# A convolution and gated-MLP kernel: the transposes of the middle x on VectorE in 32-row pieces, and x loaded in place

**Trace summary.** The page is one execution under the profiler, slowest core; times in us unless marked ns, Lnnn a source line. Parts: engine busy times, 40 slices in busy tenths (PEclk is TensorE's granted clock), DMA queues, the critical chain, the costliest instruction groups (busy, mean ns, idle before and its releaser), DMA issues.

```text
span 1047.3 us, 14112 instructions
## 1 busy us (share of the span) xinstructions
PE 1020.5 (97%) x4725; PEld 844.8 (81%) x4725; DVE 537.9 (51%) x735; ACT 412.3 (39%) x611; POOL 68.7 (7%) x103
## 2 busy tenths in 40 slices
PE   5799999999999999999999999999999999999997
PEld 4787888888888888888888888888888888888885
DVE  6675553745446463555537454464645545364333
ACT  4565332643325432453326432354324533253221
POOL 8211000001000100000000000000000000000000
PEclk8899999999999999999999999999999999999999
DMA  7452200032002210032000320022100320000001
GB/s 216 139 141 48 46 16 1 37 70 54 0 0 61 59 40 0 0 90 56 14 0 25 76 59 0 0 60 61 40 0 0 89 56 15 0 15 26 1 1 43
DMA packets 88642, 43.33 MB, mean 41 GB/s; under 512 B 69516, under 2 KB 76488, under 8 KB 87592
## 3 DMA queue, kind: packets, MB, share of 16 engines
q1 hardware_dynamic: 88616, 43.01, 16.3%
HBM read 34.50 MB, written 8.47 MB: 41 GB/s over the span
## 4 chain that ended last, share of the span: by engine, by line
PE 94%; DVE 2%; POOL 2%; ACT 1%; issue 1%; DMA 0%; POOLq 0%; SPq 0%; DVEq 0%; ACTq 0%
PE ring L1551 18%; PE ring L1550 18%; PE ring L1549 18%; PE ring L1618 8%; PE down L1550 8%; PE down L1551 8%; PE down L1549 8%; PE td L1551 2%; PE td L1550 2%; PE td L1549 2%; PE ring L1582 1%; PE down L1673 1%; PE down L1523 1%; DMA stage<-in_L_cond_A_down 0%; PE td L1502 0%
## 5 line engine op out<-in xcount | busy, mean ns | idle before, releaser
L1551 PE MATMUL ring<-xT_hi,wgs_lo 128*128 128x512 f32 x704 | 276.4, 393 | 0.0
L1549 PE MATMUL ring<-xT_hi,wgs_hi 128*128 128x512 f32 x704 | 275.6, 391 | 0.7 <-DVE silu L1359 0.7
L1550 PE MATMUL ring<-xT_lo,wgs_hi 128*128 128x512 f32 x704 | 275.1, 391 | 0.0
L1359 DVE TENSOR_TENSOR silu<-silu,ring 128x512 f32<-128x512 f32 (+1 forms) x88 | 60.4, 687 | 255.9 <-PE ring L1618 250.9
L992 ACT CAST act_hi<-silu 128x512 fp32r<-128x512 f32 (+1 forms) x88 | 54.6, 621 | 257.5 <-DVE silu L1359 257.5
L1549 PEld LDWEIGHTS ring<-xT_hi,wgs_hi 128*128 128x128 f32 x704 | 132.3, 188 | 29.3 <-DVE silu L1359 1.1
L1550 PEld LDWEIGHTS ring<-xT_lo,wgs_hi 128*128 128x128 f32 x704 | 132.2, 188 | 28.4
L1551 PEld LDWEIGHTS ring<-xT_hi,wgs_lo 128*128 128x128 f32 x704 | 132.2, 188 | 27.8
L1549 PE MATMUL down<-wds_hi,act_hi 128*128 128x512 f32 (+1 forms) x352 | 137.6, 391 | 0.0
L1551 PE MATMUL down<-wds_hi,act_lo 128*128 128x512 f32 (+1 forms) x352 | 137.4, 390 | 0.0
L1550 PE MATMUL down<-wds_lo,act_hi 128*128 128x512 f32 (+1 forms) x352 | 137.4, 390 | 0.0
(11 more groups left out here) (203 smaller groups left out, 1155.1 us busy)
## 6 DMA issues: line engine op xcount, KB each, us to landing
toep<-kernel_rows SPq DMA_DIRECT2D x32, 256.0 KB, 3.3
x_quads<-in_x SPq DMA_DIRECT2D x448, 16.0 KB, 1.7
x_in<-in_x SPq DMA_DIRECT2D x28, 256.0 KB, 2.7
out_x<-resid SPq DMA_DIRECT2D x7, 1024.0 KB, 4.4
stage<-in_L_cond_W_gate SPq DMA_DIRECT2D x10, 256.0 KB, 3.1
stage<-in_L_cond_W_up SPq DMA_DIRECT2D x10, 256.0 KB, 3.4
stage<-in_L_cond_W_down SPq DMA_DIRECT2D x10, 256.0 KB, 4.1
resid<-in_x SPq DMA_DIRECT2D x1, 1024.0 KB, 8.0
```

The source lines that it names most:

```text
L1359: dve.tensor_tensor(silu, silu, self.bank(t, ("u", fc))[0:features(fc)[1], 0:tok], ALU.mult)\
L1549: pe.matmul(out, lh, rh, start=start, stop=False)
L1550: pe.matmul(out, lh, rl, start=False, stop=False)
L1551: return pe.matmul(out, ll, rh, start=False, stop=stop)
```

**Timings so far.**

- time, median of 3 runs: 1049.07 us (1046.78 to 1050.06)
- profiled execution, its time / its span: 1049.05 us / 1047.3 us
- PE busy: 1020.5 us (97%), 4725 matmuls
- PEld busy: 844.8 us (81%)
- DVE busy: 537.9 us (51%), 735 instructions
- ACT busy: 412.3 us (39%), 611 instructions
- POOL busy: 68.7 us (7%)
- TensorE's granted clock, mean: 0.991

**Computes.**

```python
mask = (jnp.arange(Lq) < length[:, None]).astype(u.dtype)
u_m = u * mask[:, None, :]
...
y = jnp.fft.irfft(u_f * k_f, n=n)[..., :Lq]
y = y + u_m * D[:, None]
return y * mask[:, None, :]
...
gate = lora_add(jnp.einsum('bnh,fh->bnf', x, W_gate), x, A_gate, B_gate)
up = lora_add(jnp.einsum('bnh,fh->bnf', x, W_up), x, A_up, B_up)
act = jax.nn.silu(gate) * up
down = lora_add(jnp.einsum('bnf,hf->bnh', act, W_down), act, A_down, B_down)
...
x = x + _L0_cond_ref(x, itok_B_8_3872, ...)
x = x + _L1_cond_ref(x, W_gate, ..., itok_B_2_6, 0)
```

**Patch.** For the seven tiles in the loop:

- A new step `Y` follows `D`: VectorE transposes `x_mid` of a channel in 16 instructions, each a 32-row by 4x32-column set of 32x32 blocks put at its transposed place, into a new tile `xT`. The step `X` then has nothing on TensorE: ScalarE and VectorE split `xT` into `xT_hi` and `xT_lo` in two halves of two channels. The first tile still goes the old way.
- `X` leaves the ring of banks, so no `C` takes two slots any more.
- TensorE's order at the end of a tile: all down products of block 9, then half of those of block 10, then `lora_in`, the first weights, the other half.
- The `x_in` tile goes: after the copy of `x_mid` to `resid`, one 1 MB transfer loads the next tile's x into `x_mid`, and `D` adds onto it.
- The `toep` tile goes: the Toeplitz rows land in `tl`, and the low part is made in place. A load into a slot of it waits for the convolution that used the slot, where it waited for the split before.

```diff
         before_toep = -(-nc.sbuf_base // 32) * 32
-        self.toep = sb("toep", [P, max(self.nx, 2), L])
-        self.g_fac = nc.alloc_sbuf_tensor_at(f"g_fac_{groups}", [P, H, 2 * NA], F32, offset=before_toep)
+        if not stacked:
+            self.toep = sb("toep", [P, max(self.nx, 2), L])
+            self.g_fac = nc.alloc_sbuf_tensor_at(f"g_fac_{groups}", [P, H, 2 * NA], F32, offset=before_toep)
 
...
             if stacked:
+                self.g_fac = pp("g_fac", [P, H, 2 * NA])
                 self.zeros = pp("zeros", [H, PAD])
...
         self.silu = sb("silu", [P, tok])
-        self.x_in = sb("x_in", [P, self.nx, L])
+        if stacked:
+            self.xT = sb("xT", [P, KC, tok])
+        else:
+            self.x_in = sb("x_in", [P, self.nx, L])
         self.u_mask = sb("u_mask", [P, self.nx, L])
...
         self.tl = zoned("tl", [P, self.nx, L], 3)
+        if stacked:
+            self.toep = self.tl[:, :, :].bitcast(F32)
 
...
 
-        self.ssm_at = {3 + k: [("Q", k)] * (stacked and k < ht) + [(s, k - 1) for s in "CD" if k > 0] +
+        self.ssm_at = {3 + k: [("Q", k)] * (stacked and k < ht) + [(s, k - 1) for s in ("CDY" if stacked else "CD") if k > 0] +
                        [(s, k) for s in "UT" if k < ht] for k in range(ht + 1)}
...
         whole = [u for fc in range(1, FC) for u in gate_up[fc] + [k for k in self.ssm_at.get(fc, []) if k[0] in kinds]] + \
-            turned + lora
+            (turned if not stacked else []) + lora
 
...
 
+        def load_next(t):
+
+            sp.wait_ge(sem("resid_ready"), t + 1)
+            sp.dma_start(self.x_mid[:, :, :], self.x[:, bass.ds(sp.snap((t + 1) * ht), ht), :]).then_inc(sem("x_loaded"), 16)
+
         def load_x(t, j):
...
 
+            sp.wait_ge(sem("toep_ready"), h - nx + 1)
             head = self.x[:, bass.ds(at, 1), :].rearrange("(i q) o (k c l) -> c i q (o k) l", q=Q, c=QUADS, l=Q)
...
             h, s = t * ht + j, j % nx
-            if not (isinstance(h, int) and h < nx):
+            if quads:
+                load_quads(h, s, at)
+            if isinstance(h, int) and h >= nx and self.stacked:
+
+                sp.wait_ge(sem("ring_full"), self.use(-1, ("C", j - nx)) + 1)
+            elif self.stacked and quads:
+
+                sp.wait_ge(sem("x_ready"), h - nx + 1)
+            elif not (isinstance(h, int) and h < nx):
 
                 sp.wait_ge(sem("toep_ready"), h - nx + 1)
 
             sp.dma_start(self.toep[:, s, :], bass.AP(self.kernel_dram, at * KROW + PAD - (P - 1), [[1, P], [1, L]]))\
                 .then_inc(sem(f"toep_loaded{s}"), 16)
-            if quads:
-                load_quads(h, s, at)
 
...
                         load_toep(t + 1, j, at, True)
-                        load_x(t + 1, j)
+                        if j == nx - 1:
+                            load_next(t)
                     else:
...
                 act.copy(self.th[:, s, :], self.toep[:, s, :]).then_inc(sem("toep_hi"), 1)
+            elif kind == "X" and self.quads(at):
+                half = slice(j * B, (j + ht // 2) * B)
+                act.wait_ge(sem("x_turned"), ht * at + j + ht // 2)
+                act.copy(self.xT_hi[:, :, half], self.xT[:, :, half]).then_inc(sem("x_hi"), ht // 2)
             elif kind == "X":
...
                     act.copy(self.low_hi[2][:, c, :], self.low_f[2][:, :]).then_inc(sem("td_hi"), 1)
+
+        def act_high(t, fc):
+
+            rows = features(fc)[1]
+            act.wait_ge(sem("ring_free"), self.use(t, ("u", fc)) + 1)
+            act.copy(self.act_hi[0:rows, fc % 2, :], self.silu[0:rows, :]).then_inc(sem("act_hi"), 1)
 
...
 
-                act.wait_ge(sem("ring_free"), self.use(t, ("u", fc)) + 1)
-                act.copy(self.act_hi[0:rows, fc % 2, :], self.silu[0:rows, :]).then_inc(sem("act_hi"), 1)
+                if last or not self.stacked or fc < FC - 1:
+                    act_high(t, fc)
                 if fc == 2:
...
                 return
-            for j in range(ht):
-                ssm(t + 1, t, ("X", j))
+            if self.stacked:
+                act.wait_ge(sem("ring_full"), self.use(t, ("u", FC - 1)) + 1)
+                ssm(t + 1, t, ("X", 0))
+                act_high(t, FC - 1)
+                ssm(t + 1, t, ("X", ht // 2))
+            else:
+                for j in range(ht):
+                    ssm(t + 1, t, ("X", j))
 
...
                                   ALU.subtract).then_inc(sem("toep_ready"), 1)
+            elif kind == "Y":
+                dve.wait_ge(sem("x_ready"), h + 1)
+                source = self.x_mid[:, j, :].rearrange("p (k c l) -> p k c l", k=KC, l=Q)
+                target = self.xT[:, :, j * B:(j + 1) * B].rearrange("p k (i l) -> p k i l", l=Q)
+                for i in range(QUADS):
+                    for c in range(QUADS):
+                        last = dve.transpose(target[c * Q:(c + 1) * Q, :, i, :], source[i * Q:(i + 1) * Q, :, c, :])
+                last.then_inc(sem("x_turned"), 1)
+            elif kind == "D" and self.quads(at):
+                key = ("C", j)
+                bank = self.bank(at, key)
+                dve.wait_ge(sem("x_loaded"), 16 * (at + 1))
+                dve.wait_ge(sem("ring_full"), self.use(at, key) + 1)
+                masked_y = self.xT[:, :, j * B:(j + 1) * B]
+                dve.tensor_tensor(masked_y, bank[:, :].rearrange("p (k b) -> p k b", k=KC),
+                                  self.len_mask[:, :].rearrange("p (k b) -> p k b", k=KC), ALU.mult)\
+                    .then_inc(sem("ring_free"), self.use_size(at, key))
+                dve.wait_ge(sem("ring_free"), self.use(at, key) + 1)
+                x_mid = self.x_mid[:, j, :].rearrange("p (k b) -> p k b", k=KC)
+                dve.tensor_tensor(x_mid, x_mid, masked_y, ALU.add).then_inc(sem("x_ready"), 1)
             elif kind == "D":
...
                 dve.tensor_tensor(self.x_mid[:, j, :], self.x_mid[:, j, :], x_in, ALU.add).then_inc(sem("x_ready"), 1)
+            elif kind == "X" and self.quads(at):
+                half = slice(j * B, (j + ht // 2) * B)
+                dve.wait_ge(sem("x_hi"), h + ht // 2)
+                dve.tensor_tensor(self.xT_lo[:, :, half], self.xT[:, :, half], self.xT_hi[:, :, half].bitcast(F32),
+                                  ALU.subtract).then_inc(sem("x_lo"), ht // 2)
             elif kind == "X":
...
                     split_down(t, fc)
+                if self.stacked and not last and fc == FC - 1:
+                    ssm(t + 1, t, ("X", 0))
                 dve.wait_ge(sem("act_hi"), FC * t + fc + 1)
...
             if not last:
-                for j in range(ht):
+                for j in ([ht // 2] if self.stacked else range(ht)):
                     ssm(t + 1, t, ("X", j))
...
 
-            pe.wait_ge(sem("ring_free"), self.use(at, ("X", ht - 1)) + 1)
+            if self.quads(at):
+                pe.wait_ge(sem("x_lo"), ht * (at + 1))
+            else:
+                pe.wait_ge(sem("ring_free"), self.use(at, ("X", ht - 1)) + 1)
             x = [(self.xT_hi[:, k, :], self.xT_lo[:, k, :]) for k in range(KC)]
...
 
-            ssm(t + 1, t, ("X", 0))
-            down_lora(t, FC - 2)
-            down(t, FC - 2, range(ht // 2))
-            for j in range(1, ht):
-                ssm(t + 1, t, ("X", j))
-            down(t, FC - 2, range(ht // 2, ht))
-            down_lora(t, FC - 1)
+            if self.stacked:
+                down_lora(t, FC - 2)
+                down(t, FC - 2)
+                down_lora(t, FC - 1)
+                down(t, FC - 1, range(ht // 2))
+            else:
+                ssm(t + 1, t, ("X", 0))
+                down_lora(t, FC - 2)
+                down(t, FC - 2, range(ht // 2))
+                for j in range(1, ht):
+                    ssm(t + 1, t, ("X", j))
+                down(t, FC - 2, range(ht // 2, ht))
+                down_lora(t, FC - 1)
             lora_in(t)
             first_weights(t + 1)
-            down(t, FC - 1)
+            down(t, FC - 1, range(ht // 2 if self.stacked else 0, ht))
             lora_out(t)
```

**Predicted.** The prediction took TensorE to bound the kernel, with 94% of the span: 1049.1 us less 11.5 us of transposes plus 3.5 us of waits gives 1041.1 us. It predicted 1041 us, range 1036 to 1047 us.

**Outcome.** Change in run time: -0.75%.

The kernel took 1039.88 us (median of 5 runs, 1038.78 to 1041.51) against 1048.11 us before (5 runs, 1046.78 to 1050.06): ratio 0.9925, 95% interval 0.9913 to 0.9937, so 8.2 us or 0.8% faster. The gain is as large between executions of the same mean granted clock: 1049.2 to 1050.2 us before against 1041.4 to 1041.5 us at 0.990 to 0.992, and 1047.0 to 1048.0 us against 1038.8 to 1039.9 us at 0.996 to 0.998.

The account below looks back on a forecast made before the run.

Parts of the forecast that it names:

- TensorE's gain: Seven looped tiles: removing sixteen x_mid transposes a tile saves TensorE about 1.64 us each, 11.5 us in all.
- The waits at the end of a tile: TensorE waits for low_hi near 0.4 us, and about 0.1 us ahead of lora_out: 0.5 us a tile, 3.5 us in seven.
- The sum: Whole kernel: 1049.1 - 11.5 + 3.5 = 1041.1 us, 0.8% faster; faster by over 0.3% was given 0.86.
- VectorE's pieces: 448 transpose pieces on VectorE: 0.2 us each with start, 3 us a channel, making its product with silu about 2 us late.
- the idle 1.07 us of one block: In the steps with pieces, VectorE's product with silu waits 1.07 us for TensorE, so it comes about 2 us late.
- That TensorE would not wait for VectorE: Mid-tile: TensorE needs the bank only after fifteen down products and the convolution, some 5 us on, so no wait.
- The strongest rival: Pieces cost about 0.4 us, 6.4 us a channel; gate products wait some 3 us a tile; about 1058 us; slower: 0.07.
- The preparation: In the prologue, ahead of the loop, later Toeplitz and stage loads may cost up to 0.5 us.

**Why the prediction was right in its time and one step was mis-sized.**

The main cause: TensorE, which is busy almost without a pause in the loop, lost sixteen transposes a tile, and they had cost it 1.77 us (1.59 us of their own and 0.18 us of lag in the products behind them). Put back as mere added work, they cost 1.72 us a tile, and the kernel took 1053.8 us, against 1041.4 to 1041.5 us for the changed kernel at the same mean clock (1039.9 us as its median) and 1048.1 us before. The rest of the change, the transfers of x, the ring, the place of the Toeplitz rows, won next to nothing. A tile took 122.97 us with the whole change but the transposes also on TensorE, and 123.04 us in the kernel before with only the new order of its last down products.

- **TensorE's gain** was forecast at 1.64 us a tile, 11.5 us in all. Measured were 1.77 us and 12.4 us: the start-to-start time was nearly right (1.59 us), the lag of 0.09 us behind each of the two groups of transposes was left out.
- **The waits at the end of a tile** were forecast at 0.5 us, 3.5 us in all, and measured at 0.62 us, 4.3 us in all. They stand ahead of two low-rank products of TensorE, whose input (low_hi) comes from a chain of VectorE and ScalarE that starts at the end of lora_in. With six of the twelve last down products moved ahead of lora_in, the six left behind it no longer cover that chain. The wait ahead of the second low-rank product cost 0.39 us, as forecast; the one ahead of lora_out 0.23 us, not 0.1 us. The forecast let lora_in start 0.42 us earlier; its own terms give 0.32 us (1.64 less six times 0.22), and the trace shows 0.43 us against the start of the tile, so a slip and the missing lag cancelled there. The new order alone, on the kernel before, added 0.62 us a tile and made the time 1.0038 of before; with three products ahead instead of six the waits were gone, and a tile took 0.65 us less.
- **The sum** a tile, 1.77 - 0.62 = 1.15 us, is within 0.03 us of the measured fall (122.42 to 121.24 us). The first looped tile gained only 0.41 us. The medians differ by 8.2 us, where 8.0 us were forecast. That it came so close is partly luck: the gain was forecast 0.9 us too small and the waits 0.8 us too small, and the two cancelled.
- **VectorE's pieces** (a channel of x is transposed in sixteen 32-row instructions) were the mis-sized step. The forecast was 0.2 us each, 3 us a channel, and a product of silu and up about 2 us late. A piece takes 303 ns, a channel 5.05 us (0.316 us from start to start: the pieces don't overlap). In the third tile that product of block 7 starts 4.41 us behind the issue of TensorE's last product of its block, where such a product started 0.5 us behind it before: 3.9 us late. The forecast took the full transpose (128x512, 703 ns) by a quarter of its length, with too small a fixed part. From both durations, (703 - 303) / 384 elements gives 1.04 ns an element, which leaves 170 ns fixed. The Trainium skill ("VectorE: DVE Perf Modes", section "The TRN2 errata — SBUF-src ops pay a fixed extra latency per instruction") gives an fp32 tensor_tensor as (N+151)/0.96 ns; an estimate by that for 128 elements is 291 ns. The trace is near it with 303 ns for the piece, which is a transpose, and agrees with 691 ns for the 128x512 subtractions, which the formula puts at 691.
- **The forecast looked at one block alone.** It set the pieces against the idle 1.07 us of one block, one of the shortest such waits in the trace of before (block 7 had 1.99 us). But VectorE needs 12.18 us for each of these blocks with the pieces in it and TensorE 11.77 us, so the lateness grew from 3.1 us in block 5 to 3.9 us in block 7.
- **That TensorE would not wait for VectorE** held in the later tiles, but with 0.43 us to spare, not the 3 us (5 us less 2 us) that the forecast counted on; this too is partly luck. The product of block 7 ended at 397.24, and TensorE took the bank that it frees at 397.67. In the first looped tile it did not hold. One VectorE addition took 1.31 us instead of 0.69 us, and at the convolutions and gate banks of blocks 6 and 7 TensorE waited, 0.6 us.
- **The strongest rival**, pieces at 0.4 us and a time of 1058 us, was right that a fuller VectorE makes the kernel slower, but it priced this too cheap and named the smaller wait. With twenty pieces a channel, 6.3 us in all, the kernel took 1068.5 us. TensorE then waited chiefly for the low part of the Toeplitz rows, which VectorE makes behind the pieces; the waits for the product of silu and up were the smaller part.
- **The preparation** was to lose up to 0.5 us. VectorE reached the product of silu and up in block 0 of the first tile between 80.4 and 82.6 us in four profiled executions of the same preparation. TensorE's granted clock from 20 to 40 us was 0.71 in one of them and 1.00 in the others, and a wait for a load of up to 1.7 us stood in one with 1.00. A loss of 0.5 us can't be read from these runs and stays open.

**What to carry to other kernels.**

Where one engine is busy throughout, a change is worth the start-to-start time that it takes off that engine, minus the waits that its earlier arrival opens elsewhere: list each producer's end beside the time at which the engine will now ask, and leave enough independent work behind the start of the producer's chain to cover it. Here three products moved ahead instead of six were worth 0.65 us a tile. An engine at 64% of the span can be at its limit in the blocks that count: price its new instructions by a fixed part plus a part per element, fitted to two lengths, compare the two engines' time for such a block (here 12.18 us against 11.77 us), and carry what is missing on to the next block.

**What the runs showed of the hardware that was not expected.**

- A 32-row, 128-element VectorE transpose takes 303 ns and follows the one before after 316 ns, while the 128-row, 512-element one takes 703 ns. Sixteen pieces move the data of one full tile in 5.05 us, seven times the time of the one instruction. The Trainium skill ("VectorE: DVE Perf Modes", "The three transpose paths") says that this engine transposes only 32x32 blocks, each on its own; the sixteen placed pieces are what that costs here.
- Full 512-element subtractions of VectorE start 0.61 us apart though each lasts 0.69 us (381.30 and 381.91 in the trace after). The pieces don't overlap so (0.316 us apart at 0.303 us each). They are shorter, and each also reads or writes another group of 32 rows than the one before; no run here separates the two.
- TensorE's fp32 128x128 transposes, back to back, start 0.10 us apart (1.23 us for twelve, 1.67 us for sixteen), though each lasts 0.27 us. The product behind the group is then 0.31 us from its successor instead of 0.23 us. The same lag stands behind a wait: 0.34 us and 0.31 us in the trace after.
